# A bidirectional state-space stage: three PSUM banks for the decays instead of four, two for the spread of dt*u instead of one, and another order of the side work

## The diff under test

The decays get three banks instead of four and the spreads two instead of one, so all eight banks stay in use. The index of a decay's bank now counts over the whole sequence, as 64 is no multiple of three. The spread of a group is issued at the first step of the group two before it rather than the third, and waits for the product two back instead of the one before. ScalarE's copies of the last states (`keep`) move to even steps. The rest moves entries of the tables: projections and taps, the Silu of the gates (step 32 to 24, in all but a sequence's last chunk), the first gate (31 to 27) and the others (42, 58, 10 to 43, 59, 11), the output, and the dt chain.

```diff
--- before.py
+++ after.py
@@ -1203,7 +1203,7 @@
 def state_space(nc, sem, io, y, moe, x3):
 
 
-    E, AR, HG = 4, 2, 6
+    E, AR, HG, RR = 3, 2, 6, 2
     LOADS = 5 + 2 * 6
     with ExitStack() as ctx:
         sb = lambda name, shape, dt=F32: ctx.enter_context(nc.sbuf_tensor("ss_" + name, shape, dt))
@@ -1231,7 +1231,7 @@
         hs = sb("hs", [P, GN, QN])
         ps_y = pb("ps_y", [P, CW])
         ps_e = pb("ps_e", [P, E, CW])
-        ps_r = pb("ps_r", [P, CW])
+        ps_r = pb("ps_r", [P, RR, CW])
         ps_a = pb("ps_a", [P, AR, CW])
         scr = nc.dram_tensor("ss_scr", [2, 2 * NS, CW], F32, kind="Internal").ap()
         scr_dt = nc.dram_tensor("ss_scr_dt", [2, IC, P, CW], F32, kind="Internal").ap()
@@ -1249,16 +1249,16 @@
 
         at = lambda *steps: dict(zip(steps, range(len(steps))))
         each = lambda name, *steps: {m: [(name, c)] for m, c in at(*steps).items()}
-        FIN = {"vector": {10: [("gate", 3)], **each("add", 33, 38)},
-               "tensor": each("out", 29, 34)}
-        FIN3 = {"vector": {10: [("gate", 3)], **each("add", 47, 50)},
+        FIN = {"vector": {11: [("gate", 3)], **each("add", 35, 38)},
+               "tensor": each("out", 32, 35)}
+        FIN3 = {"vector": {11: [("gate", 3)], **each("add", 47, 50)},
                 "tensor": each("out", 44, 46)}
-        OWN = {"tensor": each("z", 11, 14, 19, 22),
-               "scalar": {**each("z", 17, 20, 25, 31), 32: [("zsilu",)]},
-               "vector": {31: [("gate", 0)], 42: [("gate", 1)], 58: [("gate", 2)]}}
+        OWN = {"tensor": each("z", 12, 13, 16, 17),
+               "scalar": {**each("z", 17, 18, 22, 23), 24: [("zsilu",)]},
+               "vector": {27: [("gate", 0)], 43: [("gate", 1)], 59: [("gate", 2)]}}
         OWN3 = {"tensor": each("z", 9, 10, 11, 13),
                 "scalar": {**each("z", 15, 16, 18, 19), 21: [("zsilu",)]},
-                "vector": {26: [("gate", 0)], 42: [("gate", 1)], 58: [("gate", 2)]}}
+                "vector": {27: [("gate", 0)], 43: [("gate", 1)], 59: [("gate", 2)]}}
         NORM = {"vector": {39: [("out_stat",)]}, "gpsimd": {36: [("out_stat",)]},
                 "scalar": {54 + i: [("out_norm", i)] for i in range(TT)},
                 "sync": {63: [("out_norm",)]}}
@@ -1267,12 +1267,12 @@
                  "scalar": each("in_norm0", *range(54, 54 + TT))}
         PREP3 = {"tensor": each("xnT", 14, 15, 17, 18),
                  "scalar": {**each("in_norm1", *range(4, 4 + TT)), **each("xnT", 19, 20, 22, 23)}}
-        FRONT = {"sync": {35: [("bc",)], **each("dt_out", 50, 54, 58, 62), 52: [("dt_in", 0)], 56: [("du_in", 0)]},
-                 "tensor": {**each("u", 0, 2, 4, 6), **each("conv", 9, 12, 17, 20), 27: [("xproj",)],
-                            **each("dt", 36, 37, 41, 42)},
-                 "scalar": {**each("u", 6, 8, 10, 12), **each("conv", 16, 19, 23, 27), 28: [("silu",)], 34: [("xproj",)],
-                            35: [("halo",)], **each("dt", 42, 43, 47, 48), 49: [("softplus", 0)], 51: [("softplus", 1)]},
-                 "gpsimd": each("dtu", 45, 49, 53, 57)}
+        FRONT = {"sync": {37: [("bc",)], **each("dt_out", 50, 54, 58, 62), 52: [("dt_in", 0)], 56: [("du_in", 0)]},
+                 "tensor": {**each("u", 0, 2, 3, 5), **each("conv", 10, 14, 18, 22), 29: [("xproj",)],
+                            **each("dt", 37, 38, 41, 43)},
+                 "scalar": {**each("u", 6, 8, 9, 11), **each("conv", 16, 20, 25, 29), 30: [("silu",)], 36: [("xproj",)],
+                            37: [("halo",)], **each("dt", 43, 44, 47, 49), 50: [("softplus", 0)], 52: [("softplus", 1)]},
+                 "gpsimd": each("dtu", 48, 51, 55, 58)}
         FRONT0 = {"sync": {48: [("bc",)], **each("dt_out", 57, 60, 62, 63), 58: [("dt_in", 0)], 61: [("du_in", 0)]},
                   "tensor": {**each("u", 19, 20, 21, 22), **each("conv", 25, 27, 29, 33), 42: [("xproj",)],
                              **each("dt", 49, 50, 52, 54)},
@@ -1364,9 +1364,9 @@
             if kind == "xnT":
                 return c
             if kind == "z":
-                return CHUNK_SLOTS * (s + 1) + (c if s == QB - 1 else 5 + 2 * c)
+                return CHUNK_SLOTS * (s + 1) + (c if s == QB - 1 else (5, 6, 8, 9)[c])
             if kind == "conv" and s:
-                return CHUNK_SLOTS * s + 4 + 2 * c
+                return CHUNK_SLOTS * s + (4, 7, 10, 11)[c]
             if kind == "u" and s:
                 return CHUNK_SLOTS * s + c
             return CHUNK_SLOTS * s + {"u": 4, "conv": 8, "xproj": 12, "dt": 13}[kind] + c
@@ -1600,11 +1600,11 @@
                     G, n, k = m // QN, m % QN, m // (QN * GB)
                     if m % (QN * GB) == 0:
                         act.wait_ge(dtr_in[k % 2], 16 * QN * (2 * q + k // 2 + 1))
-                    need(act, S["h_ok"], j - E + 1)
-                    nc.scalar.activation(ps_e[:, m % E], dtr[:, k % 2, G % GB], ACT.Exp, scale=A[:, d, G, n:n + 1]
+                    need(act, S["h_ok"], j - E + 1 if s or m else j)
+                    nc.scalar.activation(ps_e[:, (M * s + m) % E], dtr[:, k % 2, G % GB], ACT.Exp, scale=A[:, d, G, n:n + 1]
                                          ).then_inc(S["exp_ok"], 1)
                     done = shifted(b, s, m, 1 - 2 - E)
-                    if m % 2 and done:
+                    if m % 2 == 0 and done:
                         keep(*done)
 
                 def keep(b, s, m):
@@ -1715,7 +1715,7 @@
                     if G == 0:
                         dve.wait_ge(b_in[s % 2], 16 * QN * (2 * b + s // 2 + 1))
                     need(dve, S["sum_ok"], freed(b, s, G))
-                    nc.vector.tensor_tensor(h[:, ring(s, G)], ps_r[:, :].unsqueeze(1).broadcast_to([P, QN, CW]),
+                    nc.vector.tensor_tensor(h[:, ring(s, G)], ps_r[:, product(0, s, G) % RR].unsqueeze(1).broadcast_to([P, QN, CW]),
                                             B4[:, s % 2], ALU.mult).then_inc(S["bu_ok"], 1)
 
                 def main(b, s, m):
@@ -1730,7 +1730,7 @@
                         dve.wait_ge(S["carry_ok"], 2 * GN * carries(b, s) + 2 * G + 2)
                     dve.wait_ge(S["exp_ok"], j + 1)
                     x = h[:, ring(s, G), n]
-                    nc.vector.tensor_tensor_scan(x, ps_e[:, m % E], x, hs[:, G, n:n + 1] if s % CH else 0.0, ALU.mult, ALU.add
+                    nc.vector.tensor_tensor_scan(x, ps_e[:, (M * s + m) % E], x, hs[:, G, n:n + 1] if s % CH else 0.0, ALU.mult, ALU.add
                                                  ).then_inc(S["h_ok"], 1)
                     if n == 0 and following and (G + 1) % GB != GB - 1:
                         multiply_b(following[0], following[1], following[2] // QN)
@@ -1783,8 +1783,8 @@
                     q, c, g = QB * b + s, G // GB, G % GB
                     if g == 0:
                         pe.wait_ge(S["dtu_ok"], IC * q + c + 1)
-                    need(pe, S["bu_ok"], product(b, s, G))
-                    nc.tensor.matmul(ps_r[:, :], rep[:, g, :], dtu[:, s % 2, c], start=True, stop=True
+                    need(pe, S["bu_ok"], product(b, s, G) - RR + 1)
+                    nc.tensor.matmul(ps_r[:, product(0, s, G) % RR], rep[:, g, :], dtu[:, s % 2, c], start=True, stop=True
                                      ).then_inc(S["rep_full"], 1)
 
                 def sum_n(b, s, G):
@@ -1804,7 +1804,7 @@
 
                 def main(b, s, m):
                     ahead, behind = shifted(b, s, m, 2 * QN), shifted(b, s, m, -15)
-                    if m % QN == 2 and ahead and (m // QN + 2) % GB != GB - 1:
+                    if m % QN == 0 and ahead and (m // QN + 2) % GB != GB - 1:
                         spread(ahead[0], ahead[1], ahead[2] // QN)
                     if m % (2 * QN) == 7 and behind:
                         sum_n(behind[0], behind[1], behind[2] // QN)
```

## The program it belongs to

```python
u, z = jnp.split(jnp.einsum('bld,ed->ble', x, in_w), 2, axis=-1)
u_c = jnp.swapaxes(u, 1, 2)
u_c = jax.lax.conv_general_dilated(u_c, conv_w, window_strides=(1,), padding=[(D_CONV - 1, 0)], dimension_numbers=('NCH', 'OIH', 'NCH'), feature_group_count=D_INNER)
u = jax.nn.silu(jnp.swapaxes(u_c + conv_b[None, :, None], 1, 2))
x_dbl = jnp.einsum('bld,ed->ble', u, xproj_w)
dt = jax.nn.softplus(jnp.einsum('blr,dr->bld', x_dbl[..., :DT_RANK], dt_w) + dt_b)
Bm = x_dbl[..., DT_RANK:DT_RANK + D_STATE]
Cm = x_dbl[..., DT_RANK + D_STATE:]
dA = jnp.exp(dt[..., None] * -jnp.exp(A_log))
dBu = dt[..., None] * Bm[:, :, None, :] * u[..., None]
...
    h = dA_t * h + dBu_t
    y = jnp.einsum('bdn,bn->bd', h, C_t)
...
y = (y + u * D) * jax.nn.silu(z)
return jnp.einsum('bld,ed->ble', y, out_w)
...
return res + out_fwd + out_bwd
```

## The kernel as it stood

| what | value |
|---|---|
| median of 3 runs | 7995.63 us (7964.7 to 8005.31) |
| profiled execution: time | 7987.59 us |
| profiled execution: span | 7985.8 us |
| mean granted clock of TensorE | 0.87 |
| VectorE busy over the span | 5124.5 us (64%) |
| TensorE (matmul) busy | 6486.5 us (81%) |
| GpSimd busy | 4257.4 us (53%) |
| ScalarE busy | 3404.3 us (43%) |

### Its profile

The page is one execution under the profiler, slowest core; times in us unless marked ns, Lnnn a source line. Parts: engine busy times, 40 slices in busy tenths (PEclk is TensorE's granted clock), DMA queues, the critical chain, the costliest instruction groups (busy, mean ns, idle before and its releaser), DMA issues. The chain is left out here.

```text
span 7985.8 us, 93210 instructions
## 1 busy us (share of the span) xinstructions
PE 6486.5 (81%) x25353; PEld 3052.7 (38%) x25353; DVE 5124.5 (64%) x6712; ACT 3404.3 (43%) x5974; POOL 4257.4 (53%) x2638
## 2 busy tenths in 40 slices
PE   7899999986877758787887878878888787589997
PEld 3444444434455522232232322322222222456665
DVE  6666666645611139889898988989889898411113
ACT  1344444442000046566565666656566565111111
POOL 4212222200022239888797897979888898033333
PEclk8999999997788878898897988988888888589999
DMA  4223333214144433343233433423333242222224
GB/s 88 57 53 66 66 66 61 56 21 129 38 108 98 97 81 91 81 101 101 72 90 84 97 97 80 107 74 89 96 90 96 71 100 60 90 66 58 48 59 108
DMA packets 416600, 636.79 MB, mean 80 GB/s; under 512 B 62534, under 2 KB 227718, under 8 KB 413766
## 3 DMA queue, kind: packets, MB, share of 16 engines
q1 hardware_dynamic: 377110, 569.68, 28.6%
q0 software_dynamic: 38960, 60.97, 4.3%
HBM read 489.85 MB, written 147.10 MB: 80 GB/s over the span
## 5 line engine op out<-in xcount | busy, mean ns | idle before, releaser
L1550 POOL TENSOR_TENSOR ss_h<-ss_h,ss_C 128x1024 f32<-128x1024 f32 x1024 | 2386.9, 2358 | 352.3 <-DVE ss_h L1733 229.4
L1604 ACT ACTIVATE ss_ps_e<-ss_dtr,ss_A 128x512 f32<-128x512 f32 x2048 | 1393.3, 687 | 1254.4 <-DVE ss_h L1733 1227.5
L1733 DVE TENSOR_TENSOR_SCAN ss_h<-ss_ps_e,ss_hs,ss_h 128x512 f32<-128x512 f32 x1024 | 1235.8, 1265 | 35.4 <-ACT ss_ps_e L1604 35.4
L1733 DVE TENSOR_TENSOR_SCAN ss_h<-ss_ps_e,ss_h 128x512 f32<-128x512 f32 x1024 | 1174.2, 1204 | 21.2 <-ACT ss_ps_e L1604 21.2
L403 ACT ACTIVATE at_pt<-at_psT 128x512 f32<-128x512 f32 (+3 forms) x1536 | 711.3, 489 | 1052.7 <-PE at_psT L575 792.5
L1801 PE MATMUL ss_ps_y<-ss_h,ss_sel 128*32 128x512 f32 x4096 | 1056.2, 660 | 93.8 <-POOL ss_h L1550 93.4
L1718 DVE TENSOR_TENSOR ss_h<-ss_ps_r,ss_B 128x2048 f32<-128x2048 f32 x384 | 873.1, 2274 | 334.5 <-PE ss_ps_r L1787 218.9
L457 DVE TENSOR_REDUCE at_mx<-at_ring 128x1 f32<-128x512 f32 (+3 forms) x1536 | 783.4, 551 | 210.9 <-PE at_ring L548 129.6
L1787 PE MATMUL ss_ps_r<-ss_dtu,ss_rep 128*128 128x512 f32 x768 | 499.3, 737 | 470.8 <-DVE ss_h L1718 401.7
L1558 POOL TENSOR_TENSOR ss_h<-ss_dur,ss_B 128x1024 f32<-128x1024 f32 x256 | 598.3, 2361 | 15.5 <-issue 9.1
L1801 PEld LDWEIGHTS ss_ps_y<-ss_h,ss_sel 128*32 128x32 f32 x4096 | 229.6, 119 | 941.1 <-issue 681.8
(11 more groups left out here) (240 smaller groups left out, 9391.8 us busy)
## 6 DMA issues: line engine op xcount, KB each, us to landing
ss_dtr<-ss_scr_dt SPq DMA_DIRECT2D x512, 256.0 KB, 4.9
ss_B<-ss_scr SPq DMA_DIRECT2D x128, 256.0 KB, 4.9
ss_scr_dt<-ss_upad SPq DMA_DIRECT2D x128, 256.0 KB, 2.0
ss_dur<-ss_scr_du SPq DMA_DIRECT2D x512, 64.0 KB
ss_C<-ss_scr SPq DMA_DIRECT2D x256, 128.0 KB, 4.0
at_scr<-at_parts SPq DMA_DIRECT2D x32, 768.0 KB, 3.9
at_Qs<-at_scr SPq DMA_DIRECT2D x192, 128.0 KB, 4.7
at_Ks<-at_scr SPq DMA_DIRECT2D x192, 128.0 KB, 6.9
```

Of the source, the lines that this page charges most:

```text
L1550: nc.gpsimd.tensor_tensor(x, x, C4[:, 2 * half:2 * half + 2], ALU.mult).then_inc(S["g_ok"], 1)
L1604: nc.scalar.activation(ps_e[:, m % E], dtr[:, k % 2, G % GB], ACT.Exp, scale=A[:, d, G, n:n + 1]).then_inc(S["exp_ok"], 1)
L1733: nc.vector.tensor_tensor_scan(x, ps_e[:, m % E], x, hs[:, G, n:n + 1] if s % CH else 0.0, ALU.mult, ALU.add).then_inc(S["h_ok"], 1)
```

## Forecast, written ahead of the run

VectorE sets the pace, computing about 3240 of 3600 us, so only its idle time can be won. Credits of 170 us (100, 40, 30) less a price of 90 us (60, 30) make it 80 us faster: 7915 us, range 7825 to 8005.

## On the chip

The kernel now needs 1.4% more time.

| kernel | median of its runs | range | profiled execution: time, span |
|---|---|---|---|
| before (6 runs) | 8005.12 us | 7964.7 to 8011.59 | 7987.59, 7985.8 us |
| after (6 runs) | 8095.41 us | 8080.88 to 8125.56 | 8125.56, 8123.8 us |

The kernel after is slower: the ratio is 1.0141, with a 95% interval of 1.0117 to 1.0165. The two medians lie 90.3 us apart, a quotient of 1.0113; so the size of the loss is known to about 1.1 to 1.4%, its sign is clear. The profiled execution of after is the longest of its six, so the stage itself is compared. From the first scan to the end of the last one it takes 3986.7 us, against 3864.6 us before: 122.1 us more. What lies ahead of it and behind it takes 4088.3 to 4156.4 us over the profiled executions of all eight kernels of this study (first scan at 2914.8 to 2967.9 us), and the change does not touch it.

A forecast was written before the change was run, and what follows sets the result against it.

The forecast's parts named there:

- The price of three decay banks instead of four: ScalarE may run three scans ahead instead of four, thinning the cover of its interruptions: 90 us lost, 60 plus 30.
- the cover of ScalarE's interruptions: VectorE work hiding ScalarE's long operations falls by one scan, 1.2 us; the longest, Silu with table loads, takes 4.5 us.
- 60 us was said: Gates' Silu moved to step 24, with no product near to cover it: about 2.5 us lost in 24 of 32 chunks.
- The credit of 170 us for spreads, slots and gates: VectorE's shorter waits for spreads, ring slots and gates: 100, 40 and 30 us, together 170 us won.
- not 100: VectorE's 146.2 us wait for spreads: 100 us credited, as the second bank lets TensorE write ahead.
- where 40 were to be won: VectorE's 115.6 us wait for ring slots that late sums free: 40 us credited.
- not 30: Gates one step later give the last sum a scan of 1.2 us more: 30 us credited of 123.5 us.
- The way that the prediction saw to the other side: TensorE's lateness reaches VectorE through ScalarE's copies, which wait for projections: 4 us per chunk, 130 us, 8045 us; slower 0.18.
- VectorE computing about 3240 us of the 3600 us: Reading of the profiled stretch: VectorE sets the pace, computing about 3240 us, so only its idle time can be won.

## Looking back

### Why the prediction was wrong

The prediction was 7915 us, faster, in 7825 to 8005 us; the kernel takes 8095.41 us, slower than 8005.12 us by 1.1% by the medians and 1.4% by the ratio. The main cause is that the decays lost their fourth bank, and this cost far more than waits for decays. With the fourth bank taken away alone the kernel takes 8293.28 us against 7998.22 us, 295 us more. With the bank goes one scan of ScalarE's lead over VectorE, and so not only its decays but all its side work comes later. Its copies of the taps' results end 0.9 us ahead of the scan beside which they stand and no longer 4.5 us; TensorE waits 183 us for the copies of these, of u and of z, against 8.2 us before; and VectorE waits 162 us more for TensorE's spreads and 70 us more, in its gates, for its sums. The cause was tested by moving ScalarE's side work one step earlier in its program, so that it is released by the same scan as with four banks, with the bank still missing: 8293.28 us becomes 8050.82, and the kernel after becomes 7981.76, level with before. The same move with four banks was not run, so a gain of its own is not excluded; it would have some 77 us of waits to work on, an estimate (8.2 us for these copies, 32.2 us for the Silu of u, 36.4 us for that of the gates), and cannot be most of the 242 us unless it shortens more than these. The copies of the last states, which moved to other steps as well, were not taken apart; they stay where they are in both of these runs.

Starting from three decay banks alone, the second spread bank and the earlier place of the spread give back 95 us (8293.28 to 8198.06), and the new order another 103 us (to 8095.41). That is less than the 295 us. With the old banks the new order gives nothing that can be measured (7988.82 against 7998.22 us).

**The price of three decay banks instead of four, put at 90 us, is the step that failed.** It priced only the cover of ScalarE's interruptions, as waits of VectorE for decays. That part came out near what was said (90 us): those waits grow by 95.8 us, of which 75 us fall on the scan behind the gates' Silu, where ScalarE is away for 4.52 us and VectorE has only scans to do; 60 us was said. Without the table loads around this Silu the kernel after is 60 us faster. But the same lost scan delays the copies that TensorE needs, and the prediction put nothing in the sum for that. All of it together, in the old order, is 295 us, of which the waits for decays are 47 us.

**The credit of 170 us for spreads, slots and gates came out in the wrong place.** The two steps above give back 198 us, so as a sum it was not too high; but both were measured with three decay banks, where they repair what the missing bank has done: with the old banks the new order gives nothing that can be measured, and two spread banks beside four decay banks were not run. Against the kernel before, VectorE's waits for spreads fell by 38.8 us, not 100, those for ring slots rose by 18.5 us where 40 were to be won, and those of the gates fell by 16.5 us, not 30. The mechanism of the second spread bank is real: TensorE's waits behind VectorE's read fell from 401.7 to 8.6 us. But TensorE went on to the next wait in its order. With three decay banks, the second spread bank takes its wait behind the product from 391.3 to 9.5 us, and its wait for GpSimd's products of states with C goes from 140.8 to 416.0 us. The longer wait for GpSimd's dt*u, 69.1 to 222.0 us, is another matter: it comes with the new order, and is 187.3 us with the old banks too, where the time is that of before. With ScalarE's work a step earlier in the kernel after, spreads are waited for 130.0 us and sums by gates 33.5 us: there the credit appears.

**The additions of the output were not in the sum.** The new order leaves three steps and not four between an output matmul and its addition; VectorE waits 62.1 us there over the whole run, against 6.6 us before. With the new order and the old banks it waits 43.5 us there and 26.3 us more for spreads; shorter waits of the gates for sums (64.8 against 97.5 us) and for the Silu (none against 36.4 us) make up for it.

**The way that the prediction saw to the other side,** TensorE's lateness reaching VectorE through ScalarE, whose copies wait for projections, got 130 us, 8045 us in all, and a chance of 0.18. It has the right pair of engines, but what the runs show is the other direction: TensorE waits for ScalarE's copies. How much the way back adds stays open: with three decay banks alone ScalarE waits 117.7 us for TensorE's taps, against 71.4 us before. The copies of z, which the prediction's projections would hold up, are not it. They do wait 127.3 us for TensorE in the kernel after and 1.7 us before, but they wait 88.5 us with the new order and the old banks, at no measurable cost, and not at all with three decay banks alone and the old order, where the loss was largest.

One reading was off without harm. The prediction has VectorE computing about 3240 us of the 3600 us; but the groups that add up to this overlap, where an instruction begins a little before the one ahead of it ends, and VectorE is busy for 3157.0 us of them. The sum does not use it.

The Trainium skill, "PSUM — Partial Sum Buffer", Specifications (TRN2), counts 8 banks of 512 fp32 values per partition. Both kernels use all eight: a bank for spreads had to come from somewhere. The Trainium skill, "PSUM — Partial Sum Buffer", Engine vs sequencer instructions, calls the queues of ScalarE, VectorE and GpSimd "strict FIFO" and says that matmuls keep program order. The trace agrees: in the kernel after with ScalarE's work a step earlier, ScalarE waited 3.42 us for a projection and wrote no decay meanwhile, though the scan that freed the next bank had ended some 3.5 us before that decay began (an estimate from the four scans that took 4.79 us).

### What to carry to other kernels

A ring between two engines is also the lead of the producer's whole program. Before taking a buffer from it, list everything that the producer does in between, and who waits for that; then move that work earlier by the lead that is lost. Here this brought 242 of 295 us back with three decay banks alone, and 114 us in the kernel after, which is then level with before and no faster. A wait of an engine that is off the path is not a gain to be collected: with three decay banks TensorE, freed of 382 us behind VectorE's product, waited 275 us more for GpSimd, and only the waits of the engine that sets the pace count. Cover for a long interruption has to be read from the trace with all that stands ahead of it in order: one copy that waited 3.42 us for TensorE used up a product of 2.29 us that was to hide a Silu.

### What the runs showed of the hardware

A Silu between two Exps cost ScalarE 1.28 + 1.91 + 1.28 us with gaps of 0.02 us, 4.52 us from the first load to the next decay. The Trainium skill, "ScalarE: Activation LUTs", What ACT_TABLE_LOAD costs, gives 1283 ns for the load, with which the trace agrees (1283 ns), and some 1380 ns of drain for every switch, which would make it about 7.2 us (2 x 2.66 + 1.91, an estimate by that page). In this trace no such drain stands between the decay, the load and the Silu; the measurement decides. TensorE's granted clock is no part of the difference that can be seen: its mean is 0.87 in both profiled executions, over the whole run and over the stage.
